# A two-layer transformer block on eight cores: another common order of the same 290 steps

**Profiler page.** One profiled execution on the slowest core, in us unless ns is written; L12 is line 12 of the kernel. 1 busy time (PEld: TensorE's weight loads), 2 busy tenths in 40 slices (PEclk: granted clock), 3 DMA queues, 4 the chain that ended last, 5 costly groups with the idle time before them and its releaser, 6 DMA issues.

```text
span 290.9 us, 5130 instructions; the slowest of 8 cores (282.3 to 290.9 us)
## 1 busy us (share of the span) xinstructions
PE 252.6 (87%) x1734; PEld 181.4 (62%) x1734; DVE 174.6 (60%) x340; ACT 147.0 (51%) x315; POOL 91.4 (31%) x136
## 2 busy tenths in 40 slices
PE   0378999999889797989889598969999999899996
PEld 0246656767464644736364372928867988798995
DVE  0565698947678684677755586075726364594211
ACT  2252466687627354384644535105484176779600
POOL 3147257526323434063430414105004121103100
PEclk9999999999999998799999859799999999999999
DMA  5940244002323233231332520240000300000001
GB/s 141 276 158 20 59 92 156 28 17 67 86 47 88 65 78 81 61 82 38 85 74 66 152 67 1 50 95 20 1 2 0 106 4 2 0 1 2 3 0 36
DMA packets 14817, 17.52 MB, mean 60 GB/s; under 512 B 3804, under 2 KB 10376, under 8 KB 14792
## 3 DMA queue, kind: packets, MB, share of 16 engines
q1 hardware_dynamic: 14728, 17.14, 22.7%
q10 hardware_dynamic: 64, 0.07, 0.1%
HBM read 7.32 MB, written 0.26 MB: 26 GB/s over the span
## 4 chain that ended last, share of the span: by engine, by line
PE 52%; SPq 15%; DVE 12%; issue 9%; ACT 6%; DMA 4%; POOL 2%; DVEq 0%; ACTq 0%; POOLq 0%
PE ps L521 9%; SPq L457 8%; SPq L463 7%; PE ps L709 6%; PE ps L653 5%; PE ps L678 4%; PE ps L639 4%; DVE rmax L1153 3%; PE ps L601 3%; PE ps L693 2%; ACT probs_f L878 2%; PE ps L615 2%; PE ps L655 2%; DVE of L1161 2%; DMA qstack<-qs_hi 2%
## 5 line engine op out<-in xcount | busy, mean ns | idle before, releaser
L1153 DVE TENSOR_REDUCE rmax<-ps 128x4 fp32r<-128x1024 f32 x32 | 37.6, 1221 | 14.9 <-PE ps L678 14.8
L878 ACT ACTIVATE probs_f<-ps 128x1024 f32<-128x1024 f32 x32 | 31.1, 1022 | 11.8 <-PE ps L693 11.4
L934 POOL TENSOR_SCALAR probs_a<-probs_a,over_q 128x128 f32<-128x128 f32 x64 | 26.0, 426 | 35.2 <-DVE over_q L1109 35.2
L678 PE MATMUL ps<-kstack,qstack 100*128 100x256 f32 x128 | 25.0, 335 | 9.9 <-DMA qstack<-qs_hi 7.6
L812 ACT ACTIVATE probs_a<-ps,nmax_q 128x128 f32<-128x128 f32 x64 | 26.0, 424 | 13.4 <-DVE nmax_q L1103 13.4
L1161 DVE RECIPROCAL of<-ps 128x512 f32<-128x512 f32 x8 | 26.8, 3353 | 6.0 <-PE ps L709 6.0
L678 PEld LDWEIGHTS ps<-kstack,qstack 100*128 100x128 f32 x128 | 20.2, 223 | 15.7 <-issue 8.7
L940 POOL TENSOR_SCALAR_AFFINE_SELECT probs_a<-probs_a 128x512 f32<-128x512 f32 x16 | 10.4, 652 | 51.4 <-ACT probs_a L855 51.4
L693 PE MATMUL ps<-qstack,kstack 101*128 101x512 f32 x64 | 21.4, 434 | 4.3 <-ACT probs_f L878 4.2
L950 POOL TENSOR_TENSOR qs_hi<-q_hi,sel_bc 128x512 fp32r<-128x512 f32 x8 | 10.6, 1323 | 39.3 <-DVE q_lo L1141 39.3
L693 PEld LDWEIGHTS ps<-qstack,kstack 101*128 101x128 f32 x64 | 10.1, 188 | 16.8 <-ACT probs_f L878 10.4
(11 more groups left out here) (170 smaller groups left out, 565.3 us busy)
## 6 DMA issues: line engine op xcount, KB each, us to landing
qstack<-qs_hi SPq DMA_DIRECT2D x64, 64.0 KB
kstack<-q_hi SPq DMA_DIRECT2D x64, 32.0 KB
qstack<-qs_lo SPq DMA_DIRECT2D x32, 64.0 KB
probs_f<-in_w_l SPq DMA_DIRECT2D x4, 256.0 KB, 9.3
kstack<-q_lo SPq DMA_DIRECT2D x32, 32.0 KB
v<-in_w_l SPq DMA_DIRECT2D x4, 256.0 KB, 3.8
y<-in_bias_v SPq DMA_DIRECT2D x1, 768.0 KB, 9.9
at<-in_w_ffn SPq DMA_DIRECT2D x1, 512.0 KB, 5.8
```

The costliest lines, as they stand in the source:

```text
L678: mm = pe.matmul(o[:, c // 2, (c % 2) * SEQ:(c % 2 + 1) * SEQ], qstack[0:RMAXROW, j, h, c * P:(c + 1) * P], kstack[0:RMAXROW, j, h, :], st ...
L878: nc.scalar.activation(probs_f[:, s[2], :], scores(j, s).rearrange("p a b -> p (a b)"), ACT.Exp, scale=ROUTED_SCALE).then_inc(*freed(j, s))
L934: ins = nc.gpsimd.tensor_scalar(pp[:, e, c], pp[:, e, c], over_q[:, b, e, qb:qb + 1], 1.0, ALU.mult, ALU.mult)
L1153: nc.vector.tensor_reduce(rmax[:, j, :, h:h + 1].rearrange("p c o -> p (c o)"), scores(j, s).rearrange("p a (b c) -> p (a b) c", b=2), AX. ...
```

**Old kernel.**

- device time, median of 3 runs: 289.55 us (288.75 to 289.88)
- span of the profiled execution (slowest core, 0): 290.9 us
- spans of all eight cores: 282.3 to 290.9 us
- TensorE matmul busy: 252.6 us, 87%
- VectorE / ScalarE / GpSimd busy: 174.6 / 147.0 / 91.4 us
- mean granted TensorE clock of core 0: 0.965
- share of the last chain: TensorE, SyncE's queue, VectorE: 52%, 15%, 12%
- TensorE waits for qstack (L678): 7.6 us in 5 waits, longest 2.1

**Task.**

```python
x = L0_attn_x                                    # 16 x 256 x 128, two of the 16 on each core
xn = _layernorm(x)
# block 0: causal attention of 16 heads, and an attention routed over 4 experts (top 2)
x = x + _L0_attn_ref(xn, ...) + _L0_ffn_ref(xn, ...)
xn = _layernorm(x)
# block 1: causal attention with a tanh clamp, and a 512-wide unit layer
x = x + _L1_attn_ref(xn, ...) + _L1_ffn_ref(xn, ...)

# _L0_ffn_ref, for each expert e of 4:
    q, k, v = ((xg @ w[e] + b[e]).reshape(b, s, h, hd) for w, b in ...)
    att = jnp.einsum('bqhd,bkhd->bhqk', q, k) * sm_scale
    att = jnp.where(validg[:, None, None, :], att, -1000000000.0)
    y = jnp.einsum('bhqk,bkhd->bqhd', jax.nn.softmax(att), v) @ wo[e] + bo[e]
    out = out.at[bidx, order].add(wg[..., None] * y)
# _L1_ffn_ref:
    hidden = x @ W1 + b1
    imag = w_imag * jnp.sin(theta + hidden * 0.1)
    phase = jnp.cos(theta) * w_real + jnp.sin(theta) * w_imag
    out = relu(hidden + phase * imag * 0.1) @ W2 + b2
```

**Modification.** The list ORDER is written anew: the same 290 entries, most of them within two places of where they were. No operation, tile or transfer is added or taken away; the order of each engine's instructions, the order of VectorE's and ScalarE's shares of the splits, and the banks that the steps take change with it. Further moved are, among others, 0:W:l0_qk1 (to ahead of 1:T0), 1:RL and 1:RT (later), 1:WB (earlier), 0:X1 (from behind 1:Fs:2:3 to behind 1:Fs:2:0), 1:Ao:6 (later), 0:Cs:0, 0:Cp:4 and 0:Cs:1 (to behind 1:Fm:3:0), and 1:Hr and 0:X2 (later).

```diff
--- before.py
+++ after.py
@@ -83,25 +83,25 @@
 
 
 ORDER = """
-0:N0 0:W:rt 0:W:l0_qk0 0:T0 1:N0 0:K 0:RL 1:T0 0:Aq:0 0:RO 0:W:ffn_qk 0:Aq:1 0:W:l0_qk1 0:RT 0:Ak:1 0:W:l0_v 0:SB
-0:Fp:0 1:RL 0:W:ffn_v 0:Ak:0 1:As:1 1:Av:0 1:As:0 1:Av:2 0:Av:3 1:Ae:1 0:As:0 1:Ae:0 1:RO 0:Aq:2 0:Ae:0 0:WB 0:Ak:2
-1:At:1 0:As:1 1:Av:1 1:Av:3 0:As:2 0:Ae:1 1:RT 1:At:0 0:Av:0 0:Av:2 0:Ae:2 1:Ao:1 0:W:l0_qk3 0:Av:1 0:At:0 0:W:l0_qk2
-0:Fm:0:0 0:Fm:0:2 0:Aq:3 1:SB 0:Fm:0:1 0:Fm:0:3 0:Fp:1 1:As:2 0:W:l1_v 0:Fn:0 1:Ao:0 0:Fv:1 1:Ae:2 0:Ao:0 0:At:1
-1:Fv:1 0:Fs:0:0 0:Fs:0:1 0:Ak:3 0:Fs:0:2 0:Fs:0:3 0:Aq:4 0:At:2 1:As:3 1:Fv:0 0:As:3 1:Ae:3 1:Fp:0 0:Ak:4 0:Ae:3
-0:Ao:1 1:At:2 0:Ao:2 0:Fv:0 1:At:3 0:As:4 0:Ak:5 1:As:4 0:Hc 0:Ae:4 1:Ae:4 1:WB 1:Ao:2 0:At:3 0:Aq:5 0:Fm:1:1 0:Fm:1:3
-0:Ao:3 0:Fm:1:0 0:Fm:1:2 0:Fp:2 1:As:5 0:Fn:1 0:W:ff1 0:Fo:0 1:Ae:5 0:Fs:1:0 0:Fs:1:1 0:Ak:6 0:Fs:1:2 0:Fs:1:3 1:Ao:3
-1:At:4 0:At:4 1:Fm:0:3 1:Fm:0:0 0:Aq:6 1:Fm:0:2 1:Ao:4 1:Fm:0:1 1:Fp:1 0:As:5 1:Fn:0 0:Fo:1 0:Ae:5 1:Fs:0:0 1:Fs:0:1
-0:Ak:7 1:Fs:0:2 1:Fs:0:3 1:At:5 0:Fm:2:1 0:Fm:2:0 0:Ao:4 0:Fm:2:3 0:Aq:7 0:Fm:2:2 0:Fp:3 0:As:6 0:Fn:2 0:As:7 0:Ae:6
-1:Fo:0 0:Ae:7 0:Fs:2:0 0:Fs:2:1 0:Fs:2:2 0:Fs:2:3 0:At:5 1:Fm:1:3 1:Fm:1:0 1:Ao:5 1:Fm:1:1 1:Fm:1:2 1:Fp:2 1:As:6
-1:Fn:1 0:Fo:2 1:Ae:6 1:Fs:1:0 1:Fs:1:1 1:Fs:1:2 1:Fs:1:3 0:Ao:5 0:At:6 0:At:7 0:Fm:3:2 0:Ao:6 1:At:6 0:Fm:3:3 0:Fm:3:1
-1:Ao:6 0:Fm:3:0 0:Ao:7 1:As:7 0:Fn:3 1:Ae:7 1:Fo:1 0:Fs:3:0 0:Fs:3:1 0:Fs:3:2 0:Fs:3:3 1:Fm:2:3 1:Fm:2:2 1:Fm:2:1 0:LV
-1:Fm:2:0 1:Fp:3 0:W:l1_qk0 1:At:7 1:Fn:2 0:Fo:3 0:W:l1_qk3 1:Fs:2:0 1:Fs:2:1 1:Fs:2:2 1:Fs:2:3 0:W:l1_qk1 0:X1 1:Fo:2
-0:T1 1:Ao:7 0:Cp:0 0:W:l1_qk2 0:Cp:1 0:Cs:0 0:Cp:4 0:Cs:1 0:Cv:0 1:Fm:3:0 1:Fm:3:3 0:Cv:1 1:Fm:3:1 0:Cv:2 1:Fm:3:2
-0:Cv:3 0:Cp:2 1:Fn:3 0:Co:1 0:Co:0 1:Fs:3:0 1:Fs:3:1 0:Cp:7 1:Fs:3:2 0:Cp:3 1:Fs:3:3 0:Ct:0 0:Cs:3 1:Fo:3 0:Cs:2
-0:Cs:4 0:Cp:5 1:X1 0:Co:3 0:Cs:5 0:Co:2 1:T1 0:Hp:1 0:Cs:7 1:Cp:0 0:Ct:1 0:Co:4 1:Hp:1 1:Cs:0 1:Cp:3 1:Cp:1 0:Co:5
-1:Cv:0 1:Cv:2 1:Cs:1 0:Ct:2 0:Hp:0 0:Co:7 1:Cv:3 1:Cv:1 1:Cs:3 1:Cp:2 1:Hp:0 1:Co:0 1:Cp:5 1:Cp:4 1:Co:1 0:Cp:6 0:Hs
-1:Cs:2 1:Cs:5 1:Ct:0 1:Co:3 1:Cs:4 1:Co:2 0:Cs:6 1:Hr 1:Cp:6 1:Ct:1 1:Co:5 1:Cs:6 0:Hr 1:Cp:7 1:Co:4 1:Cs:7 0:Co:6
-1:Ct:2 0:X2 1:Co:6 0:Ct:3 1:Co:7 1:X2 1:Ct:3 0:X3 1:X3
+0:W:rt 0:N0 0:W:l0_qk0 0:T0 1:N0 0:W:l0_qk1 0:K 0:RL 1:T0 0:Aq:0 0:W:ffn_qk 0:Aq:1 0:RO 0:RT 0:Ak:1 0:W:l0_v 0:SB
+0:Fp:0 0:Ak:0 1:As:1 1:Av:2 1:Av:0 1:As:0 0:W:ffn_v 0:Av:3 1:Ae:1 1:RL 0:As:0 1:Ae:0 1:RO 0:Aq:2 0:Ae:0 0:WB 0:Ak:2
+1:At:1 0:As:1 0:W:l0_qk2 1:Av:3 0:Av:1 0:As:2 0:Av:2 1:Av:1 0:Ae:1 0:W:l0_qk3 1:At:0 0:Av:0 0:Ae:2 1:RT 1:SB 0:Fm:0:2
+0:Aq:3 1:Ao:1 0:At:0 0:Fm:0:0 0:Fm:0:1 0:Fm:0:3 0:Fp:1 1:As:2 0:W:l1_v 0:Fn:0 1:Ao:0 0:Fv:1 1:Ae:2 0:Ao:0 0:At:1
+1:Fv:1 0:Fs:0:0 0:Fs:0:1 0:Ak:3 0:Fs:0:2 0:Fs:0:3 0:Aq:4 0:At:2 1:As:3 1:Fv:0 1:WB 0:As:3 1:Ae:3 1:Fp:0 0:Ak:4 0:Hc
+0:Ae:3 1:At:2 1:At:3 0:Ao:2 0:Ao:1 0:Fv:0 0:As:4 0:Ak:5 1:As:4 0:Ae:4 0:Aq:5 1:Ae:4 1:Ao:2 0:At:3 0:Fm:1:2 0:Fm:1:1
+0:Fm:1:3 0:Fp:2 0:Ao:3 0:Fm:1:0 0:Ak:6 1:As:5 0:Fn:1 0:W:ff1 0:Fo:0 1:Ae:5 0:Fs:1:0 0:Fs:1:1 0:Fs:1:2 0:Fs:1:3 0:Aq:6
+1:Ao:3 1:At:4 1:Fm:0:2 0:At:4 1:Fm:0:3 1:Fm:0:0 1:Ao:4 1:Fm:0:1 1:Fp:1 0:As:5 1:Fn:0 0:Fo:1 0:Ae:5 1:Fs:0:0 1:Fs:0:1
+0:Ak:7 1:Fs:0:2 1:Fs:0:3 1:At:5 0:Fm:2:3 0:Aq:7 0:Fm:2:2 0:Fm:2:1 0:Ao:4 0:Fm:2:0 0:Fp:3 0:As:6 0:Fn:2 0:As:7 0:Ae:6
+1:Fo:0 0:Ae:7 0:Fs:2:0 0:Fs:2:1 0:Fs:2:2 0:Fs:2:3 0:At:5 1:Fm:1:1 1:Fm:1:2 1:Ao:5 1:Fm:1:0 1:Fm:1:3 1:Fp:2 1:As:6
+1:Fn:1 0:Fo:2 1:Ae:6 1:Fs:1:0 1:Fs:1:1 1:Fs:1:2 0:At:6 0:Ao:5 0:At:7 1:Fs:1:3 0:Fm:3:3 0:Ao:6 1:At:6 0:Fm:3:1 0:Fm:3:2
+1:As:7 0:Fm:3:0 0:Ao:7 0:Fn:3 1:Ae:7 1:Fo:1 0:Fs:3:0 0:Fs:3:1 0:Fs:3:2 0:Fs:3:3 1:Fm:2:3 1:Ao:6 1:Fm:2:1 1:Fm:2:0
+1:Fm:2:2 1:At:7 1:Fp:3 1:Fn:2 0:W:l1_qk0 0:Fo:3 0:W:l1_qk1 1:Fs:2:0 0:X1 0:LV 1:Fs:2:1 1:Fs:2:2 1:Fs:2:3 0:W:l1_qk3
+1:Fo:2 0:T1 0:W:l1_qk2 1:Ao:7 0:Cp:0 0:Cp:1 1:Fm:3:1 1:Fm:3:3 0:Cv:0 0:Cv:1 1:Fm:3:0 0:Cs:0 0:Cp:4 0:Cs:1 1:Fm:3:2
+0:Cv:3 0:Cv:2 1:Fn:3 0:Co:1 0:Co:0 1:Fs:3:0 1:Fs:3:1 0:Cp:2 0:Cp:7 1:Fs:3:2 0:Cp:3 1:Fs:3:3 0:Ct:0 0:Cs:3 0:Cs:2
+0:Cs:4 1:Fo:3 0:Cp:5 1:X1 0:Co:3 0:Cs:5 0:Co:2 1:T1 0:Hp:1 0:Cs:7 1:Cp:0 0:Ct:1 0:Co:4 1:Hp:1 1:Cp:1 1:Cs:0 1:Cp:3
+0:Co:5 1:Hp:0 0:Hp:0 1:Cs:1 0:Ct:2 0:Co:7 1:Cv:3 1:Cv:1 1:Cv:0 1:Cv:2 1:Cs:3 1:Cp:2 1:Co:0 1:Cp:5 1:Cp:4 1:Co:1 0:Hs
+0:Cp:6 1:Cs:2 1:Ct:0 1:Cs:5 1:Co:3 1:Cs:4 1:Co:2 0:Cs:6 0:Hr 1:Cp:6 1:Ct:1 1:Co:5 1:Cp:7 1:Cs:6 1:Co:4 1:Cs:7 0:Co:6
+1:Ct:2 1:Co:6 1:Hr 1:Co:7 0:Ct:3 1:X2 1:Ct:3 0:X2 0:X3 1:X3
 """
```

**After the run.** Change in run time: +3.0%.

The new order takes 298.84 us (median of 4 runs, 297.73 to 299.16) against 289.72 us for the kernel before in the same session: ratio 1.030, 95% interval 1.0265 to 1.0335, 9.1 us slower. The forecast was 295 us, with 290 to 299 as its range, so the measured time lies 0.2 us inside the upper end. Times are medians of all executions of a kernel; the ratios leave out the few executions that ran in a slower state, most of them with a lower granted clock on one die.

A forecast was written before the change was run, and what follows sets the result against it. Taken as bound: TensorE from about 200 us on, before that the stacks that SyncE copies. 289.6 + 6.4 (Fm later, less done) + 1.0 (clock) - 1.5 (start) = 295.5; predicted 295 us, range 290 to 299.

The forecast's parts named there:

- start 6.5 to 8 us later, at about 188.5, and land at 205.6: Batch 1's fourth stack: X1 ahead of three Fs delays SyncE's copies by 6.5 to 8 us.
- some 7 to 9 us of work to fill the 17.1 us: it waits 8 to 10 us: TensorE ahead of 1:Fm:3: too little work for the 17.1 us from Fs to data, so an 8 to 10 us wait.
- no longer fill 3.5 us of the wait: Ahead of 1:Fm:3: Cs:0, Cp:4, Cs:1 and Cv:0, about 3.5 us, now lie behind the first Fm.
- A lower clock after the wait, 1 us: TensorE after the long idle stretch ahead of Fm: 1 us added for a lower clock.
- an earlier X1 that keeps TensorE at its full clock: Case for faster, at X1 of batch 0: full clock kept, wait only 2 us, start gives 3 us: 288 us; faster 0.13.
- 1.5 us gained, since SyncE's queue hands an earlier start down: Kernel start: l0_qk1 split earlier and batch 1's router later free batch 0's rows sooner, 1.5 us gained.
- only swaps dense TensorE work, nothing: End of the kernel: the new order swaps dense TensorE work there, with no change in time.
- 6.4 for Fm starting later with less done: Batch 1's fourth group: Fm starts 2.9 us later with 3.5 us less done, 6.4 us lost.
- The slack of 4.3 us: Before, fourth stack of batch 1: data ready at about 198.4, TensorE reaches 1:Fm:3 at 202.68, 4.3 us after.

The follow-up runs named there:

- the kernel with the whole stretch: Order of before with only the 33 entries from 1:Fm:2:2 to 0:Cv:3 in the new sequence: 298.52 us against 289.12, ratio 1.0313.
- the whole stretch in its old sequence: New order with the 33 entries from 1:Fm:2:2 to 0:Cv:3 put back in the old sequence: 291.13 us, ratio 1.004 to the kernel before.

**Why the prediction was right, and where a step failed.**

The main cause: the product X1 of batch 0 was moved ahead of the last three score products (Fs) of batch 1's third routed group. SyncE issues the 24 copies of the next group only after the last of those, and their data is there 16.6 us after the first issue. TensorE then had 9.5 us of work and short waits left before the products Fm that use the data, partly because four other steps (Cs:0, Cp:4, Cs:1, Cv:0) had been put behind the first Fm; so it stood still for 5.5 to 7.2 us. With X1 alone put back the new order took 291.2 us instead of 298.8. With X1 alone moved in the old order the kernel took 293.1 us, 3.2 us more than the one before; with the 33 entries around X1, the four steps among them, taken into the old order it took 298.5 us, ratio 1.031, the whole loss.

- *SyncE's copies "start 6.5 to 8 us later, at about 188.5, and land at 205.6".* Right on the slowest core, and in part by luck. They started at 188.04 there, 6.75 us later than on the slowest core before. But that core had been far behind the others: by the medians of eight cores the copies moved by 9.0 us, from 175.7 to 184.7. With X1 alone put back they start at 177.6, so 7.1 us are X1's place and 1.9 us come from the steps before it. The chain that ended last goes through exactly these pieces in the kernel after (start, duration, what), and the last copy landed at 204.54:

```profile
187.28 0.74 PE ps L693 x2
188.04 0.52 SPq L457
...
202.56 1.98 DMA qstack<-qs_hi
204.54 0.14 issue
204.68 2.05 PE ps L678 x8
```

  The Trainium skill, "DMA: Bandwidth & Descriptors", section "Anatomy of one DMA — SWDGE (gpsimd) path", says that a DMA's semaphore wait happens on the sequencer that issues it, ahead of dispatch. The rows agree: the first copy is issued where the last Fs ends, and the other 23 queue behind it, one each 0.63 us.
- *TensorE has "some 7 to 9 us of work to fill the 17.1 us: it waits 8 to 10 us".* Right in kind, too large: it waited 5.5 to 7.2 us on the eight cores. On the slowest, 9.5 us lay between the last Fs and the idle stretch, 6.5 us of them work and the rest short waits (1.35 and 1.48 us among them), and the data was used 16.6 us after the first issue, not 17.1: the landing, 1.98 us in the rows above, counts from the start of the last issue, not from its end.
- *The steps Cs:0, Cp:4, Cs:1 and Cv:0, put behind the first Fm, no longer fill 3.5 us of the wait.* Right. With X1 early, the wait was 1.9 to 4.1 us with them ahead of Fm in the old order and 5.2 to 7.9 us in the kernel with the whole stretch; putting them back in the new order left 1.5 to 4.3 us. What they cost in time is less sure: between those two pairs of kernels the ratio moves by 0.020 in one and by 0.006 in the other. With X1 in its old place they cost nothing that was measured (ratio 1.0028 with them behind the first Fm, 1.004 with the whole stretch in its old sequence, and no wait on any core), since the copies then land in time. So the two moves act together.
- *A lower clock after the wait, 1 us.* It came, and was larger than that, but the runs do not show how much of it is a net cost, because the kernel before had slow products too. Windows of the kernel after, each with its length, the busy time of TensorE, weight loads, VectorE, ScalarE and GpSimd, the granted clock, and the DMA engines' share and GB/s:

```profile
197.60:204.70 7.10, 0.02 (x1) 0.05 (x1) 0.94 (x2) 0.00 (x0) 1.10 (x3) 0.76 0.43 97
204.70:208.00 3.30, 3.30 (x12) 3.01 (x13) 2.02 (x2) 0.00 (x0) 0.00 (x0) 0.50 0.02 5
208.00:215.00 7.00, 6.62 (x46) 5.08 (x45) 3.48 (x4) 5.79 (x9) 1.29 (x2) 1.00 0.00 0
```

  For 3.3 us after the idle stretch the granted clock was 0.50, which is 1.2 GHz; there the first eight products of Fm took 2.05 us, where they took 1.12 us before. Half of 3.3 us, 1.65 us, is an estimate of what the level cost there. The Trainium skill, "TensorE: Matmul & The Clock Gate", section on the clock gate, says that TensorE's clock is gated to half when it has been idle and comes back once it is busy; by that rule a long wait costs more than its length, and the trace agrees.

  The prediction read its 1 us from X1 before, 5.47 us for 32 products "after a gap"; the idle time ahead of them was only 0.28 us, but the granted clock was 0.50 there too. The same kind of window on the slowest core of before:

```profile
181.70:185.10 3.40, 3.40 (x17) 3.40 (x18) 0.69 (x1) 1.22 (x2) 0.95 (x2) 0.50 0.19 43
```

  In its old place X1's 32 products took 5.43 to 5.47 us on four of the eight cores and 3.84 us on the other four; in the new place they took 3.73 to 3.74 us on every core. The prediction had named this, an earlier X1 that keeps TensorE at its full clock, as a way in which the new order could be faster; that much of it came true. The mean granted clock of the eight cores did not fall over the whole kernel (median 0.960 before, 0.965 after).
- *The start gives "1.5 us gained, since SyncE's queue hands an earlier start down".* This step failed. The start did gain: by the medians of the eight cores the first stack's copies began 1.6 us earlier (24.6 against 26.2 us) and the third's 2.2 us (77.5 against 79.7). But the fourth's began 0.8 us later (95.7 against 94.9). TensorE used up the lead: between 60 and 97 us it has three new waits on every core (1.3, 0.9 and 0.9 us, for probs_a and by_key), and on three of the eight its granted clock fell in that time (to 0.61 from 80 to 88 us on the slowest), on none before. With only the 108 entries of the middle, from about 60 us on, taken into the old order, the kernel had the same three waits and took 291.2 us, ratio 1.0038. With the 33 entries around X1 in their old sequence the new order is at 1.004 (0.9997 to 1.0084): no gain is left. When a stack's copies start is set by TensorE there, not by the queue alone.
- *The end "only swaps dense TensorE work, nothing".* Right: from batch 1's X1 to the last product it takes 65.6 us before and 65.0 us after, by the medians.

The predicted loss was 5.9 us (6.4 for Fm starting later with less done, 1.0 for the clock, 1.5 of gain taken off); 9.1 were measured. Putting the 33 entries around X1 back took 7.7 us away (298.84 to 291.13), where the prediction had 7.4 for them. The rest of the order then brought 1.4 us of loss (9.1 - 7.7) where 1.5 us of gain were predicted, and those 2.9 us are nearly all of the 3.2 us missing. Seen from the old order the division is another: there the same 33 entries cost 9.4 us (298.52 against 289.12), 2.0 more than predicted, and the rest comes to about nothing. The parts do not add up, but either way the 1.5 us of gain are missing. The slack of 4.3 us between the data and its first use was read from one core, and that core was typical here: before, 19.8 to 22.2 us lie between the first copy and the first Fm on the eight cores, median 21.4. With the 16.6 us that the data took after, this leaves 3.2 to 5.6 us.

What stays open: which of the moved entries in the middle makes the waits for probs_a and by_key, what the four steps behind the first Fm cost in time, and what the change of the clock costs after all. None of these was tried by itself.

**What to carry to other kernels.**

In a common order of steps, look for the step whose end releases a long chain off the main engine (here the last Fs, before 24 copies that take 15.1 us to issue and have landed 16.5 us after the first issue), put no other work ahead of it that can wait, and keep work of that length between it and its user. One dense product moved ahead of it, over three score products, cost 3.2 us in the old order, where more other work was left to fill the wait, and 7.6 us in the new one, where less was left, with no instruction added. A time gained early counts only if no later stage is held by something else, so follow it from stage to stage before adding it to the sum, and read such places on all cores, not on the slowest alone.

**What the runs showed of the hardware that was not expected.**

After an idle stretch of 5.2 us or more the next products were slow on every core: the first eight of Fm took 2.04 to 2.05 us in the kernel after (waits of 5.5 to 7.2 us) and in the one with the 33 entries alone (5.2 to 7.9 us), where they took 1.12 us before. In the kernel with X1 alone moved, after shorter waits of 1.9 to 4.1 us, they took 1.19 to 2.05 us. So what follows a shorter wait differs from core to core within one run. It differs without a long wait too: after an idle 0.28 us, X1's 32 products took 5.47 us on one core of the kernel before and 3.84 us on another.

That one core is a poor witness also showed: the spans of the eight cores of the kernel before are 282.3 to 290.9 us, and the pages of the two slowest cores differ by 6.1 us (290.9 and 297.0), where the timed medians differ by 9.1 and the medians of the spans by 9.7 (284.5 and 294.2).
